# Input pieces with semaphores of their own, a written-out integer feed-forward, and the last gate inside the last feed-forward

## What was changed

The eight transfers of `x` are issued in the first block, each with a semaphore of its own, and the first norm waits for the piece it reads; the switch weights are loaded inside the block of the first norm. The integer feed-forward is written out without a loop, with three buffers in place of two and its down product later relative to the up products; its silu and residual come one chunk later. The last feed-forward takes over silu, the product with `s`, the residual and the store, with silu(y) = 0.5·y·(1 + tanh(y/2)).

```diff
+        for n in X_MOVES:
+            STEPS[n] = Step(ctx.enter_context(nc.semaphore(n)), 16)
+            STEPS[n].base = 0
...
-            gelu_ffn(nc, ps, m, a, layer)
-        finish(nc, m, out)
...
+            for k in range(8):
+                at = slice(k * (N // 8), (k + 1) * (N // 8))
+                sp.dma_start(m["x"][:, at], a["x"][:, at]).then_inc(S[f"x{k}"].sem, 16)
             for step in [step for step in S.values() if step.base]:
                 sp.sem_inc(step.sem, step.base)
...
-    load(nc, [(m["x"][:, k * (N // 8):(k + 1) * (N // 8)], a["x"][:, k * (N // 8):(k + 1) * (N // 8)]) for k in range(8)])
...
-def finish(nc, m, out):
...
-def add_gated(dve, m, gate, i, u):
...
-        load(nc, [(both[:, P:], a["L0_ffn_switch_w"]), (sb[:], a["L0_ffn_switch_b"].partition_broadcast(P))])
+        early = [(both[:, P:], a["L0_ffn_switch_w"]), (sb[:], a["L0_ffn_switch_b"].partition_broadcast(P))]
+        early_in = (S["loaded"].sem, S["loaded"].base + 16 * len(early))
...
+                for dst, src in early:
+                    sp.dma_start(dst, src).then_inc(S["loaded"].sem, 16)
+                sp.wait_ge(*early_in)
...
+                        pe.wait_ge(S[f"x{c // 2}"].sem, 16)
...
+                    if c == 4:
+                        pe.wait_ge(*early_in)
...
+                        if n == 0:
+                            dve.wait_ge(*early_in)
...
+    S, R = STEPS, 2 * ROUNDS
     FT = HID1 // P
+    OUT_AT = 4
     with ExitStack() as mem:
         buf = on_chip(nc, mem)
 
         raw = buf("raw", P, 3, HID1, dt=I32)
         w = buf("w_deq", P, 3, HID1)
+        sg, hd, gate = buf("silu_gate", P, 3, C), buf("hid1", P, 3, C), buf("gate", P, 2, C)
         load(nc, [(raw[:, 0], a["L1_ffn_w_gate"]), (raw[:, 1], a["L1_ffn_w_up"]),
                   (raw[:, 2].rearrange("p (f d) -> p f d", f=FT),
                    a["L1_ffn_w_down"].rearrange("(f p) d -> p f d", p=P))])
+
+        def tokens(c):
+            return slice(c * C, (c + 1) * C)
+
+        def steps():
+            for e in range(-FT, FT * R):
+                yield e, e // FT, e % FT
+
+        with Stage(1, prep=2, gate_ps=FT * R, up=FT * R, act_a=FT * R, gated=FT * R, down=FT * R, silu=R, weighed=R,
+                   added=R), nc.Block() as block:
             @block.tensor
             def _(pe):
+                pe.wait_ge(*S["prep"].at(0, 1))
+                for e, c, f in steps():
+                    if e >= 0:
+                        pe.wait_ge(*S["gated"].at(0, e))
+                        if f == 0:
+                            pe.wait_ge(*S["silu"].at(0, c - 2))
+                        pe.matmul(ps[:, OUT_AT + c % 2], w[:, 2, f * P:(f + 1) * P], hd[:, e % 3], start=(f == 0),
+                                  stop=(f == FT - 1)).then_inc(*S["down"].inc)
+                    if 0 <= e + 2 < FT * R:
+                        u = e + 2
+                        pe.wait_ge(*S["gated"].at(0, u - 2))
+                        pe.matmul(ps[:, 2 * (u % 2)], w[:, 1, u % FT * P:(u % FT + 1) * P], m["xn"][:, tokens(u // FT)],
+                                  start=True, stop=True).then_inc(*S["up"].inc)
+                    if 0 <= e + 3 < FT * R:
+                        u = e + 3
+                        pe.wait_ge(*S["act_a"].at(0, u - 2))
+                        pe.matmul(ps[:, 2 * (u % 2) + 1], w[:, 0, u % FT * P:(u % FT + 1) * P], m["xn"][:, tokens(u // FT)],
+                                  start=True, stop=True).then_inc(*S["gate_ps"].inc)
 
             @block.scalar
             def _(act):
                 act.preload_act_table_set("silu_and_others")
+
+                def branch(c):
+                    act.wait_ge(*S["down"].at(0, FT * c + FT - 1))
+                    act.wait_ge(*S["added"].at(0, c - 2))
+                    act.activation(gate[:, c % 2], ps[:, OUT_AT + c % 2], ACT.Silu).then_inc(*S["silu"].inc)
+
+                for e, c, f in steps():
+                    if e >= 0:
+                        act.wait_ge(*S["gate_ps"].at(0, e))
+                        act.wait_ge(*S["gated"].at(0, e - 3))
+                        act.activation(sg[:, e % 3], ps[:, 2 * (e % 2) + 1], ACT.Silu).then_inc(*S["act_a"].inc)
+                    if f == 1 and c >= 1:
+                        branch(c - 1)
+                branch(R - 1)
 
             @block.vector
             def _(dve):
+                dve.tensor_copy(w[:], raw[:]).then_inc(*S["prep"].inc)
+                dve.wait_ge(*S["prep"].at(0, 0))
+                dve.tensor_scalar(w[:], w[:], float(np.float32(1.0 / 127.0)), None, ALU.mult).then_inc(*S["prep"].inc)
+
+                def add(c):
+                    dve.wait_ge(*S["silu"].at(0, c))
+                    dve.tensor_tensor(gate[:, c % 2], gate[:, c % 2], m["s"][:, tokens(c)], ALU.mult)\
+                        .then_inc(*S["weighed"].inc)
+                    dve.wait_ge(*S["weighed"].at(0, c))
+                    dve.tensor_tensor(m["x"][:, tokens(c)], m["x"][:, tokens(c)], gate[:, c % 2], ALU.add)\
+                        .then_inc(*S["added"].inc)
+
+                for e, c, f in steps():
+                    if e >= 0:
+                        dve.wait_ge(*S["act_a"].at(0, e))
+                        dve.wait_ge(*S["up"].at(0, e))
+                        dve.wait_ge(*S["down"].at(0, e - 3))
+                        dve.tensor_tensor(hd[:, e % 3], sg[:, e % 3], ps[:, 2 * (e % 2)], ALU.mult).then_inc(*S["gated"].inc)
+                    if f == 2 and c >= 1:
+                        add(c - 1)
+                add(R - 1)
...
-def gelu_ffn(nc, ps, m, a, layer):
+def gelu_ffn(nc, ps, m, a, layer, out):
...
+                if out is not None:
+                    for c in range(R):
+                        sp.wait_ge(*S["both"].at(0, c))
+                        sp.dma_start(out[:, c * C:(c + 1) * C], m["x"][:, c * C:(c + 1) * C]).then_inc(S["stored"].sem, 16)
+                    sp.wait_ge(S["stored"].sem, 16 * (PRIME + R))
...
+                def sigmoid(c):
+                    act.wait_ge(*S["added"].at(0, c))
+                    act.wait_ge(*S["both"].at(0, c - 2))
+                    act.activation(gate[:, c % 2], m["xn"][:, c * C:(c + 1) * C], ACT.Tanh, scale=0.5).then_inc(*S["tanh"].inc)
...
+                    if out is not None and f == 1 and c >= 1:
+                        sigmoid(c - 1)
+                if out is not None:
+                    sigmoid(R - 1)
 
...
+                def finish(c):
+                    at = slice(c * C, (c + 1) * C)
+                    dve.wait_ge(*S["tanh"].at(0, c))
+                    dve.scalar_tensor_tensor(gate[:, c % 2], gate[:, c % 2], 1.0, m["xn"][:, at], ALU.add, ALU.mult)\
+                        .then_inc(*S["fused"].inc)
+                    dve.wait_ge(*S["fused"].at(0, c))
+                    dve.tensor_tensor(gate[:, c % 2], gate[:, c % 2], m["s"][:, at], ALU.mult).then_inc(*S["weighed"].inc)
+                    dve.wait_ge(*S["weighed"].at(0, c))
+                    dve.scalar_tensor_tensor(m["x"][:, at], gate[:, c % 2], 0.5, m["x"][:, at], ALU.mult, ALU.add)\
+                        .then_inc(*S["both"].inc)
...
+                    if out is not None and f == 2 and c >= 1:
+                        finish(c - 1)
                 add(R - 1)
+                if out is not None:
+                    finish(R - 1)
```

More of the change, by code:

```diff
@@ L103 @@
 POOL_MOVES = ["moved0", "moved1"]
+X_MOVES = [f"x{k}" for k in range(8)]
 def cols(i, u, width, parts=2):
@@ L151, in build @@
             local_attention(nc, ps, m, a, layer)
-            gelu_ffn(nc, ps, m, a, layer)
-        finish(nc, m, out)
+            gelu_ffn(nc, ps, m, a, layer, out if layer == DEPTH - 1 else None)
 def on_chip(nc, mem):
@@ L481, in _ @@
                     sp.dma_start(tile_rows(sorted_x, 8 * k, 8), zeros[:]).then_inc(S["loaded"].sem, 16)
-                sp.wait_ge(S["loaded"].sem, S["loaded"].base + 16 * (len(later) + TILES // 8 + 1))
+                sp.wait_ge(S["loaded"].sem, S["loaded"].base + 16 * (len(early) + len(later) + TILES // 8 + 1))
             @block.tensor
@@ L545, in first_norm @@
         S["g5"].base += 1
-        S["loaded"].base += 16 * (len(later) + TILES // 8 + 1)
+        S["loaded"].base += 16 * (len(early) + len(later) + TILES // 8 + 1)
         with Stage(1, prep=1, prep_sb=1), nc.Block() as block:
@@ L1258, in integer_ffn @@
 def integer_ffn(nc, ps, m, a):
-    S, R = STEPS, ROUNDS
+    S, R = STEPS, 2 * ROUNDS
     FT = HID1 // P
+    OUT_AT = 4
     with ExitStack() as mem:
@@ L1267, in integer_ffn @@
         w = buf("w_deq", P, 3, HID1)
-        sg, hd, gate = buf("silu_gate", P, 2, C), buf("hid1", P, 2, C), buf("gate", P, 2, C)
+        sg, hd, gate = buf("silu_gate", P, 3, C), buf("hid1", P, 3, C), buf("gate", P, 2, C)
         load(nc, [(raw[:, 0], a["L1_ffn_w_gate"]), (raw[:, 1], a["L1_ffn_w_up"]),
@@ L1271, in integer_ffn @@
                    a["L1_ffn_w_down"].rearrange("(f p) d -> p f d", p=P))])
```

(14 more changed lines are left out.)

## The program it belongs to

```python
xn = _layernorm(x)
s = _L0_attn_ref(xn, ...); g = _silu(_L0_ffn_ref(xn, ...))   # routed experts
x = x + s * g
xn = _layernorm(x)
s = _L1_attn_ref(xn, ...)
wg, wu, wd = w_gate / 127, w_up / 127, w_down / 127           # int32 weights
g = _silu((_silu(xn @ wg.T) * (xn @ wu.T)) @ wd.T)            # hidden 384
x = x + s * g
...                                                           # third layer
xn = _layernorm(x)
s = _L3_attn_ref(xn, ...)
g = _silu(_L3_ffn_ref(xn, ...))       # twice: local attention, then a gelu feed-forward (341, padded to 384)
return x + s * g
```

## The kernel as it stood

| what | value |
|---|---|
| median of the timed runs | 3316.05 us |
| the profiled execution: its time, its span | 3298.43 us, 3296.7 us |
| TensorE busy, share of the span | 2889.4 us, 88% |
| VectorE busy | 2272.7 us, 69% |
| ScalarE busy | 2065.4 us, 63% |
| mean granted TensorE clock | 0.946 |
| integer feed-forward, 903 to 1043 us: TensorE busy, clock | 129.52 of 140 us, 0.99 |
| last feed-forward, 3119 to 3238 us: TensorE and ScalarE busy | 118.05 and 97.18 of 119 us |
| table loads of ScalarE in that feed-forward | three a chunk, 1283 ns each |
| from 3269 us to the end: TensorE, VectorE, ScalarE busy | 0, 20.8, 11.3 us |

### Profiler output for the unedited kernel

The page is one execution under the profiler, slowest core; times in us unless marked ns, Lnnn a source line. Parts: engine busy times, 40 slices in busy tenths (PEclk is TensorE's granted clock), DMA queues, the critical chain, the costliest instruction groups (busy, mean ns, idle before and its releaser), DMA issues. The chain is left out here.

```text
span 3296.7 us, 64734 instructions
## 1 busy us (share of the span) xinstructions
PE 2889.4 (88%) x19916; PEld 1803.3 (55%) x19916; DVE 2272.7 (69%) x3245; ACT 2065.4 (63%) x5546; POOL 1041.8 (32%) x1162
## 2 busy tenths in 40 slices
PE   5799999988898699758699999998979999999896
PEld 3577987755533244426366666664435666666542
DVE  3666556666734589547688888884448888888545
ACT  3466656667523544333378778786847788877685
POOL 0233433310000034000255555552225555555320
PEclk9899999989899799879799999999989999999998
DMA  4200210000000000110000000000000000000001
GB/s 129 71 19 20 67 54 18 21 10 4 8 0 0 15 0 0 51 29 0 17 1 0 0 0 0 0 0 8 0 17 2 0 0 0 0 0 0 8 0 51
DMA packets 82856, 51.43 MB, mean 16 GB/s; under 512 B 28720, under 2 KB 75440, under 8 KB 82736
## 3 DMA queue, kind: packets, MB, share of 16 engines
q1 hardware_dynamic: 78640, 41.56, 4.5%
q0 software_dynamic: 4096, 8.40, 0.9%
HBM read 31.59 MB, written 18.35 MB: 15 GB/s over the span
## 5 line engine op out<-in xcount | busy, mean ns | idle before, releaser
L1840 PE MATMUL banks<-wqkv,hf 128*128 128x512 f32 x768 | 433.7, 648 | 77.6 <-ACT qt L1972 47.3
L1959 ACT ACTIVATE probs<-banks,minus_max,rnorm 128x128 f32<-128x128 f32 x1024 | 454.9, 465 | 3.1 <-DVE minus_max L2044 3.1
L1901 POOL TENSOR_TENSOR qk_cross<-qk_raw,rope_scaled 128x512 f32<-128x512 f32 x256 | 364.2, 1443 | 27.3 <-POOL hf L372 15.3
L1886 POOL TENSOR_TENSOR qk_rot<-qk_rot,rnorm 128x512 f32<-128x512 f32 x128 | 158.1, 1235 | 535.6 <-ACT rnorm L1996 528.6
L2074 DVE TENSOR_TENSOR qk_rot<-qk_raw,rope_scaled 128x512 f32<-128x512 f32 x256 | 292.7, 1183 | 22.9 <-ACT qk_raw L1989 22.9
L2024 DVE COPY probs_t<-banks 128x512 f32<-128x512 f32 x256 | 176.9, 691 | 89.6 <-PE banks L1818 85.4
L1959 ACT ACTIVATION_READ_ACCUMULATOR probs<-banks,minus_max,rnorm 128x1 f32 x1024 | 219.0, 214 | 0.0
L735 ACT ACTIVATE probs<-banks,minus_max 128x128 f32<-128x128 f32 (+1 forms) x512 | 207.9, 425 | 14.3 <-DVE minus_max L774 12.1
L1840 PEld LDWEIGHTS banks<-wqkv,hf 128*128 128x128 f32 x768 | 117.9, 193 | 138.4 <-issue 54.6
L1979 ACT ACTIVATE qk_raw<-banks 128x512 f32<-128x512 f32 x128 | 76.4, 597 | 174.8 <-PE banks L1840 174.8
L1832 PE MATMUL banks<-v_tok,probs_t 128*64 128x64 f32 x3072 | 174.6, 228 | 10.5 <-DVE probs_t L2024 10.5
(11 more groups left out here) (335 smaller groups left out, 7099.3 us busy)
## 6 DMA issues: line engine op xcount, KB each, us to landing
sorted_x<-zero_rows SPq DMA_DIRECT2D x10, 512.0 KB, 6.3
rows_in<-sorted_x SPq DMA_DIRECT2D x18, 256.0 KB, 3.1
sorted_y<-rows_out SPq DMA_DIRECT2D x18, 256.0 KB, 2.4
x_res<-in_x SPq DMA_DIRECT2D x8, 512.0 KB, 6.6
out_x<-x_res SPq DMA_DIRECT2D x16, 256.0 KB, 2.0
w1b<-in_L_ffn_w SPq DMA_DIRECT2D x8, 256.0 KB, 4.5
s_branch<-in_L_ffn_w SPq DMA_DIRECT2D x8, 256.0 KB, 6.2
w1g<-in_L_ffn_W SPq DMA_DIRECT2D x8, 256.0 KB, 3.0
```

The costliest lines, as they stand in the source:

```text
L1840: pe.matmul(ps[:, misc(k, j)], hf[:, n // 2 % 2, 0, n % 2 * P:(n % 2 + 1) * P], wqkv[:, w:w + QW], start=True, stop=True).then_inc(*S[name ...
L1886: pool.tensor_tensor(heads, heads, rn[:, (k + 2) % 4, 8:].unsqueeze(2).to_broadcast([P, HEADS, DH]), ALU.mult).then_inc(*S["unit"].inc)
L1901: last = pool.tensor_tensor(by_half(tw[:, n, at]), by_half(qk[:, n, at])[:, :, ::-1, :], tab[:, n, 2 * w + 1].rearrange("p (a d) -> p a d" ...
L1959: last = act.activation(pr[:, k % 2, head], ps[:, 2 * (k % 2) + par, c * P:(c + 1) * P], ACT.Exp, scale=rn[:, k % 4, head:head + 1], bias= ...
```

## Timing with the edit

The edit saved 1.5% of the run time.

| | before | after |
|---|---|---|
| median of the timed runs | 3315.64 us (4 runs, 3312.03 to 3316.49) | 3263.93 us (4 runs, 3260.04 to 3267.36) |
| ratio, 95% interval | | 0.9846 (0.9829 to 0.9863), that is 51 us less (45 to 57) |
| the profiled execution: its time, its span | 3298.43, 3296.7 us | 3260.89, 3258.3 us |
| TensorE busy | 2889.4 us, 88% | 2881.3 us, 88% |
| VectorE, ScalarE busy | 2272.7, 2065.4 us | 2279.7, 2064.6 us |

The medians differ by 51.7 us and the two profiled spans by only 38.4 us. That gap is a finding of its own; the experiments take it up.

A forecast was written before the change was run, and what follows sets the result against it. It took the start as bound by the input's landing and both feed-forward stages by TensorE; 12.6 + 16.2 + 20.8 = 49.6 us, 3316 − 50 = 3266 us. It predicted 3267 us, 8 in 10 between 3257 and 3287.

The forecast's parts named there:

- The start: Before the first norm: transfers issued first bring the first matmul from 26.28 to 13.7 us, a gain of 12.6 us.
- The integer feed-forward: TensorE-bound stage with gaps: the new order leaves none, 8.75 to 7.74 us a chunk over 16 chunks, 16.2 us gained.
- The end: Last feed-forward: merged tanh and VectorE operations fit beside TensorE; last residual ends near 3273.3 instead of 3294.1, gaining 20.8 us.
- the delay of the last add by the chunk before it: In the merged end, finish of chunk 14 delays the last add by about 1.1 us.
- The sum itself: In the merged end, last add at 3268.28 us plus 1.1, 0.75, 0.7 and 2.3, given as near 3273.3 us.
- The rival of the table loads: Last feed-forward: tanh outside Gelu's table set adds two 1.28 us loads a chunk, up to 19 us, 3285 us; one in five.
- The rival of the clock: Later stages: busier TensorE is granted a two per cent lower clock, 3325 us; ending slower was given 0.02.
- The base of its sum: Whole kernel: the starting time of 3316 us, from which the rounded gain of 50 us was taken.

The follow-up runs named there:

- the second traces of the two kernels: The kernels before and after, each unedited and traced again in a single run: 3316.49 us before, 3268.03 us after.

## Looking back

### Why the prediction was right, and which step of it missed

The main cause of the 51.7 us (3315.64 to 3263.93 us) is that three stretches in which TensorE stood idle or waited were closed: the wait for the input and the switch weights at the start (12.5 us), gaps in the integer feed-forward (16.5 to 18.1 us), and the separate last pass, in which TensorE does nothing (21.7 us). Each part was also timed alone. Against 3313.28 us, the start alone took 3298.28, the integer feed-forward alone 3293.28 and the merged end alone 3291.08, 15.0, 20.0 and 22.2 us less. These add up to 57 us, at the upper end of the interval of the whole (45 to 57 us less); runs of one kernel lie 4 to 13 us apart. Between the second traces of the two kernels the three stretches give 50.9 us and the spans differ by 49.2. So the agreement is not exact term by term: other stages moved by a few microseconds either way, as told below.

**The start, predicted 12.6 us.** The prediction moved the first matmul from 26.28 to 13.7 us by adding the transfers' issue time to the set-up; it came at 13.79 us, 12.5 us earlier. The set-up's constants do start 4.0 us later, as their semaphores are raised behind the eight issues. The prediction was also right that data would not bind. The transfer rate falls from 396 to 48 GB/s at 12.6 us, all pieces are in by 14.0 us at the latest, and the wait that ends last ahead of the first matmul is a buffer's zeroing on GpSimd. But it said that nothing computes before because the input has not landed, and that is only part of it: in the kernel before the block that waits for the input is over at 21.61 us, and a block of its own for the switch weights takes the next 3.4 us. So about 9 us of the gain come from issuing the input early and 3.4 us from loading the switch weights inside the first norm. The two were not run apart, and no run leaves out the separate semaphores; with nearly all data landed when the norm begins, at 12.52 us, there is little for them to gain.

**The integer feed-forward, predicted 16.2 us.** The stage was taken to be TensorE's products plus gaps, 8.75 us a chunk against 7.74 without a gap. It measured 8.79 and 7.72 us, and the stage fell from 143.5–143.7 us to 125.6–127.0. The size was right, but one step was wrong: the prediction put the whole gap down to the order of the products. With the old order and buffers kept and only the loop written out, a chunk took 8.54 us. So 0.25 us of the 1.07 us belonged to the loop, and 0.82 us to the new order with its third buffer and with a semaphore of its own for the gate product; these were not separated. Timed, writing out alone is worth 8 us (5 to 11), while the stage in its trace is 5.1 us shorter (143.5 to 138.4); the norm behind it, at a higher granted clock (0.92 against 0.85), is 4.6 us shorter too. Most of the 0.82 us is the down product's wait for VectorE. Over the stage the old order, written out, takes 12.8 us more than the new one: 8.8 us are TensorE's idle time that ended there, none in the new order, and the other 4 us stand in its busy time, 129.56 against 125.62 us for the same products.

**The end, predicted 20.8 us.** The time from the last matmul to the end fell from 28.5 to 6.8 us, 21.7 us. The chunks kept their 9.44 us, so the sixteen tanh and the three VectorE operations a chunk do run beside TensorE. The term that was mis-sized is the delay of the last add by the chunk before it: 1.1 us was predicted, 0.75 us measured (the last two adds stand 6.21 us apart, before 5.46). The last chunk's add, tanh and three operations took 3.6 us, where 3.75 were put down. The sum itself was also added 0.2 us too high: 3268.28 and its terms give 3273.1 us, not 3273.3.

**The rival of the table loads, given one in five, up to 19 us.** It did not happen: the tanh starts 0.59 us after the start of the Gelu in front of it and the next Gelu 0.52 us after the tanh, with no load between. The stage has 43 table loads, for Gelu, Ln and Exp, as it has before. The page "ScalarE: Activation LUTs" of the Trainium skill, in its section "Table sets: the hidden batching unit", says that tables are loaded as named sets and not per function; by that rule a function of the active set costs only itself, and the trace agrees (0.62 us a tanh). The rival was priced too low. ScalarE was busy 97.18 of 119 us in this stage, 7.7 us a chunk; with a tanh and two more loads that is 10.9 us and not 10.6, so the loads could have cost up to 23 us and not 19.

**The rival of the clock.** The strongest way to end slower was a lower granted clock after a busier TensorE. Its mean over the kernel was 0.949 before and 0.952 after in the second traces (0.946 and 0.953 in the first ones). That says little of the stages that stayed: the last pass, which went away, had a mean of 0.53. With the integer feed-forward alone, whose TensorE is then busy without a gap, every later stage took what it took before to within 1.5 us. A small piece of the fear came true elsewhere: the last gelu feed-forward runs up to its first add at a mean granted clock of 0.73, before 0.80, and both gelu feed-forwards take 164.7 us in place of 162.1. This costs 5.2 us of the gain in both traces of the full kernel. It appears with none of the three parts alone, and its cause is open. In the other direction, the norm behind the integer feed-forward took 84.9 and 81.6 us in the two traces after, before 86.2 and 86.1.

**What the prediction did not ask.** It took stage times from a trace whose execution took 3298.43 us while the timed runs took 3312 to 3316. The base of its sum was the timed 3316 us, and that was the right choice. A second trace of the same kernel spans 3314.8 us, and 18.5 us of the difference lie in the two latent attentions (223.0 and 226.1 against 236.1 and 231.5 us). The stages that the prediction priced were the same in both traces to 0.2 us, so the sum held; that was not checked ahead, and in part it is luck. But the first trace of before set against the one of after shows the change paying 12 us back in the latent attentions, which is not so: every other trace, with or without any part of the change, has them at 230 to 236 us, seven traces in all.

### What to carry to other kernels

When the profiled execution and the timed runs of one kernel differ by about as much as a term of your sum, take a second trace before explaining a difference between kernels; here it would have produced a cause that does not exist. To size a merge of a tail pass into the stage ahead, count what remains behind the last chunk, then check that the added operations fit into each engine's idle time per chunk and that their function needs no table load. When a loop is written out and reordered at once, run the written-out old order too: here writing out gave 0.25 of the 1.07 us a chunk.

### What the runs showed of the hardware

- The unchanged kernel ran its latent attentions at 13.2 to 13.4 us a pair of sequences in one execution and at 13.9 to 14.1 in another, at nearly the same granted clock (0.97 and 0.96 against 0.96 and 0.98). Six traces of changed kernels, whose latent attentions are the same, have 13.7 to 14.1 us. In the slower ones VectorE's product `ot` waits in 30 of 32 cases for something that the profile calls remote (45.8 us in all in the second trace of before, 40.7 to 59.2 in the others), and not once in the faster one. What that is was not tested.
- At the start of the gelu feed-forward, behind a wait of 5.7 us for the stage's weights, TensorE runs at a granted clock of 0.50, the lower of its two levels (1.2 GHz): two passes take 2.08 us, and 1.02 us once the clock is at 1.00. How long it stays low is worth 2.6 us a stage and differed between kernels whose instructions there are the same.
- The clock also differs between two executions of one kernel: the norm behind the integer feed-forward took 84.9 us at a mean of 0.86 and 81.6 us at 0.92, both in the kernel after.
- A switch of ScalarE's table costs 1.28 us here and nothing visible ahead of it or behind it: in the first trace of after the operation ahead ends at 3231.65 us, the load starts at 3231.66, and the Gelu that needs it starts at 3232.96. The page "ScalarE: Activation LUTs" of the Trainium skill, in the section "What ACT_TABLE_LOAD costs", gives about 2.66 us for a switch with its drain. The measurement decides: 1.30 us from the start of the load to the start of the Gelu.
